# Starting every large on-chip tensor on a multiple of 2048 bytes in a float32r graph-convolution kernel

## The chip, the cores and the metric

The kernel runs on one core of a Trainium2 chip. The metric is the device time of one execution in microseconds, the median of several runs; lower is better.

## The reference

```python
def _L0_gnn_ref(input, A, W):          # x: 8192x128, adj: 8192x8192, W: 128, all float32
    hidden = input * W
    return A @ hidden

x = _layernorm(x + _L0_gnn_ref(x, adj, L0_gnn_W), axis=-1)   # (v - mean) / sqrt(var + 1e-5)
```

The matrix adj is 256 MiB and is read once; everything else is small beside it.

## The kernel before

The host hands adj over as 256 tiles of 128 partitions x 4 chunks x 512 columns (float32, 1 MiB, 8192 bytes in each partition), transposed so that the contraction runs over the partitions. Sixteen tiles make one group, that is 512 rows of the result; there are 16 groups. x arrives as 64 chunks of 128 rows, in 16 loads of four chunks (2048 bytes in each partition).

To get a product close to float32 out of float32r matrix products, every operand is split in two. ScalarE (ACT) copies a tile of `raw` into `a_hi`, rounded to float32r (L189), and VectorE (DVE) makes the rest, `a_lo` = `raw` - `a_hi` (L235). x is split in the same way, by ACT into `x_hi` (L178) and by GpSimd (POOL) into `x_lo` (L224). TensorE (PE) makes 12 matmuls of 512 columns for each tile: four of `x_hi` with `a_hi` (L314), four of `x_lo` with `a_hi` (L319), four of `x_hi` with `a_lo` (L324); the chunks of x are the weights and the chunks of the tile the moving operand. All 192 matmuls of a group add up in one PSUM bank of `sums`.

The first two groups are interleaved tile by tile (`PAIR`), so that each load of x serves two tiles; the 16 loads of x therefore fall into the first 32 tiles. `raw` has 6 slots, `a_hi` and `a_lo` 3 each. The sync engine's queue (SP) issues the loads in order (L140 for x, L148 and L150 for adj); from the seventh tile on it waits until DVE has finished with the slot (`lo_made`).

After a group, ACT scales its sums by W into `yT` (L198), PE turns it in four transposes (L336), DVE adds x into `z` (L241), makes the statistics (L245, L250 and small operations of 4 columns), ACT takes a root (L203), and DVE writes the rows to `o_sb` (L284), which SP stores (L154). For all groups but the last this stands between the tiles of the next group, at fixed distances (`COPY_AFTER` to `STORE_AFTER`).

The tensors in SBUF are laid one behind the other in the order in which the program asks for them, each on the next multiple of 32 bytes. 16384 bytes at the bottom of each partition are reserved, and four small constants take 128 more, so the first tensor begins at byte 16512. This gives, before:

| tensor | first byte | past a multiple of 2048 by |
|---|---|---|
| x_sb, x_hi, x_lo | 16512, 49280, 82048 | 128 |
| w_sb, ident_sb | 114816, 114848 | 128, 160 |
| raw, a_hi, a_lo | 115360, 164512, 189088 | 672 |
| yT, z | 213664, 215712 | 672 |
| o_sb | 218112 | 1024 |

Each slot of `raw`, `a_hi` and `a_lo` is 8192 bytes, each chunk in it 2048; so all chunks of these three begin 672 bytes past a multiple of 2048. A chunk of `x_hi` or `x_lo` is 512 bytes.

Of the kernel before, what the change touches and what calls it, by code (L numbers as in the profile page):

```python
# [5 lines left out]
F32 = mybir.dt.float32  # L6
# [4 lines left out]
P = 128  # L11
ROWS = 512
CHUNKS = 4
EPS = 1e-5


RAW = 6
# [19 lines left out]
def resnorm_program(nc, x, adj, w, ident, out):  # L37
# [9 lines left out]
    BLOCKS = ROWS // P  # L47
# [26 lines left out]
        return CHUNKS + t  # L74

    with ExitStack() as ctx:  # L76
        def sb(name, shape, dt=F32):
            return ctx.enter_context(nc.sbuf_tensor(name, shape, dt))

        def sem(name):  # L80
            return ctx.enter_context(nc.semaphore(name))

        x_sb = sb("x_sb", [P, NC, F])
        x_hi = sb("x_hi", [P, NC, F], F32R)
        x_lo = sb("x_lo", [P, NC, F], F32R)
        w_sb = sb("w_sb", [P, 1])
        ident_sb = sb("ident_sb", [P, P])
        raw = sb("raw", [P, RAW, CHUNKS, ROWS])
        a_hi = sb("a_hi", [P, HI, CHUNKS, ROWS], F32R)
        a_lo = sb("a_lo", [P, LO, CHUNKS, ROWS], F32R)  # L90
        yT = sb("yT", [P, ROWS])
        z = sb("z", [P, BLOCKS, F])
        stats = sb("stats", [P, BLOCKS, 6])
        mean = sb("mean", [P, BLOCKS])
        gap = sb("gap", [P, BLOCKS])
        within = sb("within", [P, BLOCKS])
        var = sb("var", [P, BLOCKS])
        root = sb("root", [P, BLOCKS])
        rstd0 = sb("rstd0", [P, BLOCKS])
        newton = sb("newton", [P, BLOCKS])  # L100
        rstd = sb("rstd", [P, BLOCKS])
        o_sb = sb("o_sb", [P, BLOCKS, F])

        sums = ctx.enter_context(nc.psum_tensor("sums", [P, BANKS, ROWS], F32))
        turned = ctx.enter_context(nc.psum_tensor("turned", [P, BLOCKS, F], F32))
# [122 lines left out]
        def _(vec):  # L228
# [18 lines left out]
            def variance(g):  # L247
                done = g * VEC_STEPS
                for b in range(BLOCKS // 2, BLOCKS):
# [8 lines left out]
                vec.tensor_tensor(gap[:, :], gap[:, :], gap[:, :], ALU.mult).then_inc(vec_step, 1)  # L258
                vec.tensor_scalar(within[:, :], within[:, :], 1.0 / F, EPS, ALU.mult, ALU.add)\
                   .then_inc(vec_step, 1)  # L260
# [109 lines left out]
```

## Time and profile before

| | |
|---|---|
| time, median of 3 runs | 746.7 us (746.68 to 746.86) |
| the profiled execution's own time | 746.91 us |
| its span, first to last instruction | 745.1 us |
| PE matmuls, busy share of the span | 98% |
| DVE, ACT, POOL, busy share | 86%, 69%, 6% |
| DMA, mean over the span | 372 GB/s |

The span is what the profile's rows divide; the 1.8 us between it and the execution's time lie before the first instruction and after the last. A matmul is shown longer than the distance to the next one, because matmuls overlap; what counts for the time is that distance. Matmul records are few per cent short, so counts of a window can be one or two too low.

### The profile page before, as it was taken

How to read it: one execution, taken by the hardware profiler on the slowest of the kernel's cores; microseconds unless marked ns; L12 is line 12 of the kernel's file. 1: busy time of each engine (PE TensorE's matmuls, PEld its weight loads, DVE VectorE, ACT ScalarE, POOL GpSimd, SP SyncE). 2: the span in 40 equal slices, each digit the busy share in tenths (PEclk: the TensorE clock that was granted, in tenths of full speed). 3: DMA queues.
4: the chain of work that ended last, by engine and by line, in shares of the span. 5: the costliest groups of instructions: out<-in, count | busy, mean ns of one | idle time of the engine just before them, and what ended most of it. 6: DMA issues, size and time to landing. Idle time of an engine off the chain costs nothing.

```text
span 745.1 us, 8081 instructions
## 1 busy us (share of the span) xinstructions
PE 730.1 (98%) x3136; PEld 583.1 (78%) x3136; DVE 643.7 (86%) x579; ACT 512.7 (69%) x309; POOL 45.9 (6%) x20
## 2 busy tenths in 40 slices
PE   6999999999999999999999999999999999999995
PEld 4777778888888888888888888888888888888884
DVE  3888889998897988989898898988979889898985
ACT  5777877676766667676676766767666676766762
POOL 2555410000000000000000000000000000000000
PEclk9999999999999999999999999999999999999999
DMA  8999999999999999999999999999999999999970
GB/s 325 419 416 417 418 420 421 419 381 382 388 350 405 348 405 387 343 411 353 395 364 372 398 343 415 364 385 365 365 413 357 383 367 369 413 349 390 368 294 15
DMA packets 42374, 277.42 MB, mean 372 GB/s; under 512 B 4832, under 2 KB 5216, under 8 KB 9696
## 3 DMA queue, kind: packets, MB, share of 16 engines
q1 hardware_dynamic: 42336, 276.91, 95.6%
q8 instruction: 24, 0.39, 0.2%
q14 instruction: 14, 0.11, 0.0%
HBM read 272.70 MB, written 4.19 MB: 372 GB/s over the span
## 4 chain that ended last, share of the span: by engine, by line
PE 88%; DMA 8%; DVE 2%; ACT 1%; SPq 0%; issue 0%; DVEq 0%; ACTq 0%
PE sums L324 29%; PE sums L319 29%; PE sums L314 29%; DMA raw<-adj_l 8%; DVE a_lo L235 1%; ACT a_hi L189 1%; PE turned L336 1%; SPq L148 0%; DVE o_sb L284 0%; DVE z L241 0%; ACT yT L198 0%; DVE stats L245 0%; DVE stats L250 0%; SPq L140 0%; DVEq L76 0%
## 5 line engine op out<-in xcount | busy, mean ns | idle before, releaser
L235 DVE TENSOR_TENSOR a_lo<-raw,a_hi 128x2048 fp32r<-128x2048 f32 (+1 forms) x259 | 586.3, 2276 | 89.7 <-ACT a_hi L189 88.9
L189 ACT ACTIVATE a_hi<-raw 128x2048 fp32r<-128x2048 f32 (+1 forms) x259 | 491.5, 1898 | 189.2 <-PE sums L324 164.7
L314 PE MATMUL sums<-a_hi,x_hi 128*128 128x512 f32 x1024 | 284.2, 399 | 6.9 <-ACT a_hi L189 6.7
L324 PE MATMUL sums<-a_lo,x_hi 128*128 128x512 f32 x1024 | 281.9, 397 | 0.4 <-DVE a_lo L235 0.2
L319 PE MATMUL sums<-a_hi,x_lo 128*128 128x512 f32 x1024 | 280.9, 396 | 0.0
L314 PEld LDWEIGHTS sums<-a_hi,x_hi 128*128 128x128 f32 x1024 | 191.7, 188 | 54.2 <-issue 5.8
L324 PEld LDWEIGHTS sums<-a_lo,x_hi 128*128 128x128 f32 x1024 | 191.5, 188 | 50.4 <-DVE a_lo L235 4.4
L319 PEld LDWEIGHTS sums<-a_hi,x_lo 128*128 128x128 f32 x1024 | 192.7, 188 | 47.2
L224 POOL TENSOR_TENSOR x_lo<-x_sb,x_hi 128x512 fp32r<-128x512 f32 x16 | 45.7, 2857 | 50.6 <-ACT x_hi L178 50.6
L198 ACT ACTIVATE yT<-sums,w_sb 128x512 f32<-128x512 f32 x16 | 11.0, 686 | 17.9 <-PE sums L324 17.9
L284 DVE TENSOR_SCALAR o_sb<-z,mean,rstd 128x128 f32<-128x128 f32 x64 | 17.8, 341 | 0.0
L203 ACT ACTIVATE root<-var 128x4 f32<-128x4 f32 x16 | 3.3, 206 | 19.2 <-DVE var L262 19.2
L241 DVE TENSOR_TENSOR z<-turned,x_sb 128x512 f32<-128x512 f32 x16 | 11.0, 684 | 5.5 <-PE turned L336 5.5
L178 ACT ACTIVATE x_hi<-x_sb 128x512 fp32r<-128x512 f32 x16 | 9.8, 614 | 1.3 <-DMA x_sb<-x_l 1.3
L336 PEld LDWEIGHTS turned<-ident_sb,yT 128*128 128x128 f32 x64 | 7.9, 140 | 3.2 <-ACT yT L198 1.2
L336 PE MATMUL turned<-ident_sb,yT 128*128 128x128 f32 x64 | 9.6, 273 | 0.8 <-ACT yT L198 0.8
L245 DVE BATCH_NORM_STATS2 stats<-z 128x6 f32<-128x128 f32 x32 | 7.8, 286 | 0.6
L250 DVE BATCH_NORM_STATS2 stats<-z 128x6 f32<-128x128 f32 x32 | 7.7, 282 | 0.0
L257 DVE TENSOR_SCALAR mean<-mean 128x4 f32<-128x4 f32 x16 | 2.7, 171 | 0.6
L253 DVE TENSOR_TENSOR mean<-stats 128x4 f32<-128x4 f32 x16 | 2.7, 166 | 0.6
L262 DVE SCALAR_TENSOR_TENSOR var<-gap,within 128x4 f32<-128x4 f32 x16 | 2.6, 164 | 0.5
L271 DVE SCALAR_TENSOR_TENSOR newton<-rstd 128x4 f32<-128x4 f32 x16 | 2.6, 162 | 0.5
(13 smaller groups left out, 19.9 us busy)
## 6 DMA issues: line engine op xcount, KB each, us to landing
raw<-adj_l SPq DMA_DIRECT2D x255, 1024.0 KB, 7.5
x_sb<-x_l SPq DMA_DIRECT2D x16, 256.0 KB, 12.9
out_l<-o_sb SPq DMA_DIRECT2D x15, 256.0 KB, 7.9
raw<-adj_l SPq DMA_DIRECT2D x4, 256.0 KB, 4.6
out_l<-o_sb SPq DMA_DIRECT2D x2, 128.0 KB, 1.7
ident_sb<-ident_l SPq DMA_DIRECT2D x1, 64.0 KB, 7.6
w_sb<-w_l SPq DMA_DIRECT2D x1, 0.5 KB, 6.6
```

Of the source, the lines that this page charges most:

```text
L178: act.activation(x_hi[:, cs], x_sb[:, cs], ACT.Copy).then_inc(x_hi_made, 1)
L189: act.activation(a_hi[:, t % HI, chunks], raw[:, t % RAW, chunks], ACT.Copy)\
L198: act.activation(yT[:, :], sums[:, g % BANKS], ACT.Copy, scale=w_sb[:, 0:1])\
L224: pool.tensor_tensor(x_lo[:, cs], x_sb[:, cs], x_hi[:, cs].bitcast(F32), ALU.subtract).then_inc(x_lo_made, 1)
L235: vec.tensor_tensor(a_lo[:, t % LO, chunks], raw[:, t % RAW, chunks], a_hi[:, t % HI, chunks].bitcast(F32), ALU.subtract).then_inc(lo_made, 1)
L241: vec.tensor_tensor(z[:, :, :], turned[:, :, :], x_sb[:, g * BLOCKS:(g + 1) * BLOCKS], ALU.add).then_inc(vec_step, 1)
L245: vec.bn_stats(stats[:, b], z[:, b]).then_inc(vec_step, 1)
L284: vec.tensor_scalar(o_sb[:, b], z[:, b], mean[:, b:b + 1], rstd[:, b:b + 1], ALU.subtract, ALU.mult).then_inc(rows_made, 1)
L314: pe.matmul(sums[:, bank], x_hi[:, k * CHUNKS + c], a_hi[:, t % HI, c], start=(k == 0 and c == 0), stop=False)
L319: pe.matmul(sums[:, bank], x_lo[:, k * CHUNKS + c], a_hi[:, t % HI, c], start=False, stop=False)
L324: mm = pe.matmul(sums[:, bank], x_hi[:, k * CHUNKS + c], a_lo[:, t % LO, c], start=False, stop=(k == TPG - 1 and c == CHUNKS - 1))
L336: mm = pe.transpose(turned[:, b], yT[:, b * P:(b + 1) * P], ident_sb[:, :])
```

## The change

The helper that allocates the on-chip tensors gets an alignment, 2048 bytes unless another is named. The small tensors are moved behind the large ones and keep 32 bytes. No instruction, wait, queue or order of work is touched; only addresses differ. The first tensor goes from byte 16512 to 18432, `raw`, `a_hi` and `a_lo` to 116736, 165888 and 190464, and everything still fits.

```diff
+LINE = 2048
...
-        def sb(name, shape, dt=F32):
-            return ctx.enter_context(nc.sbuf_tensor(name, shape, dt))
+        def sb(name, shape, dt=F32, align=LINE):
+            return ctx.enter_context(nc.sbuf_tensor(name, shape, dt, align_bytes=align))
...
         x_sb = sb("x_sb", [P, NC, F])
         x_hi = sb("x_hi", [P, NC, F], F32R)
         x_lo = sb("x_lo", [P, NC, F], F32R)
-        w_sb = sb("w_sb", [P, 1])
-        ident_sb = sb("ident_sb", [P, P])
         raw = sb("raw", [P, RAW, CHUNKS, ROWS])
         a_hi = sb("a_hi", [P, HI, CHUNKS, ROWS], F32R)
         a_lo = sb("a_lo", [P, LO, CHUNKS, ROWS], F32R)
         yT = sb("yT", [P, ROWS])
         z = sb("z", [P, BLOCKS, F])
-        stats = sb("stats", [P, BLOCKS, 6])
-        mean = sb("mean", [P, BLOCKS])
...
         o_sb = sb("o_sb", [P, BLOCKS, F])
+        ident_sb = sb("ident_sb", [P, P])
+        w_sb = sb("w_sb", [P, 1], align=32)
+        stats = sb("stats", [P, BLOCKS, 6], align=32)
+        mean = sb("mean", [P, BLOCKS], align=32)
...
```

After it, every chunk of `raw`, `a_hi` and `a_lo` begins on a multiple of 2048, every fourth chunk of `x_sb`, `x_hi` and `x_lo` too, and `yT`, `z`, `o_sb` and `ident_sb` as well.

## Rows read from the trace of the kernel before

**Rows 1.** The page: span, busy time of each engine, granted clock in 40 slices.
```profile
span 745.1 us, 8081 instructions
...
PE 730.1 (98%) x3136; PEld 583.1 (78%) x3136; DVE 643.7 (86%) x579; ACT 512.7 (69%) x309; POOL 45.9 (6%) x20
...
PEclk9999999999999999999999999999999999999999
```

**Rows 2.** The page: the chain that ended last, by engine.
```profile
PE 88%; DMA 8%; DVE 2%; ACT 1%; SPq 0%; issue 0%; DVEq 0%; ACTq 0%
```

**Rows 3.** The chain in order of time, first 100 us: start, duration, what.
```profile
2.58 6.00 DMA raw<-adj_l
...
25.94 1.93 ACT a_hi L189
...
27.96 2.47 DVE a_lo L235
30.45 12.59 DMA raw<-adj_l
...
82.31 1.20 PE sums L324 x4
```

**Rows 4.** The same chain, from 680 us on.
```profile
680.43 0.93 PE sums L314 x4
...
683.23 0.93 PE sums L314 x4
...
732.19 0.93 PE sums L319 x4
...
734.99 0.93 PE sums L319 x4
```

**Rows 5.** Stretches, instructions on sums alone: busy (count) PE, PEld, ACT; clock; DMA.
```profile
16.00:82.31 66.31, 65.88 (x277) 50.64 (x275) 0.00 (x0) 1.00 1.02 418
...
300.00:500.00 200.00, 199.23 (x851) 159.02 (x850) 2.75 (x4) 1.00 0.98 376
```

**Rows 6.** The same view of the last matmuls.
```profile
730.00:736.86 6.86, 6.86 (x30) 5.18 (x28) 0.00 (x0) 1.00 0.00 1
```

**Rows 7.** Stretches, all work: PE, PEld, DVE, ACT, POOL; clock, DMA share, GB/s.
```profile
300.00:500.00 200.00, 200.00 (x867) 160.88 (x866) 177.06 (x160) 138.46 (x80) 0.00 (x0) 1.00 0.98 376
```

**Rows 8.** Waits of the engines: total us, times, longest.
```profile
ACT a_hi L189 <- PE sums L324: 164.7, 193, 1.3
DVE a_lo L235 <- ACT a_hi L189: 88.9, 141, 5.8
```

**Rows 9.** Groups of instructions, each shape apart: count, busy us, mean ns, idle before.
```profile
L235 DVE TENSOR_TENSOR a_lo<-raw,a_hi 128x2048 fp32r<-128x2048 f32 x255 | 583.5, 2301 | 82.5 <-ACT a_hi L189 81.7 <-PE sums L324 0.2
L189 ACT ACTIVATE a_hi<-raw 128x2048 fp32r<-128x2048 f32 x255 | 489.0, 1918 | 186.6 <-PE sums L324 164.7 <-DMA raw<-adj_l 22.0
...
L178 ACT ACTIVATE x_hi<-x_sb 128x512 fp32r<-128x512 f32 x16 | 9.8, 614 | 1.3 <-DMA x_sb<-x_l 1.3
...
L235 DVE TENSOR_TENSOR a_lo<-raw,a_hi 128x512 fp32r<-128x512 f32 x4 | 2.8, 691 | 7.2 <-ACT a_hi L189 7.2
...
L189 ACT ACTIVATE a_hi<-raw 128x512 fp32r<-128x512 f32 x4 | 2.5, 630 | 2.6 <-DMA raw<-adj_l 2.6
```

**Rows 10.** DMA from 742 to 745.2 us; the share is of 16 DMA engines' time.
```profile
DMA packets 288, 0.26 MB, mean 82 GB/s; under 512 B 32, under 2 KB 288, under 8 KB 288
...
q1 hardware_dynamic: 288, 0.26, 23.4%
```

**Rows 11.** DMA from 100 to 150 us.
```profile
DMA packets 2991, 21.01 MB, mean 420 GB/s; under 512 B 332, under 2 KB 332, under 8 KB 460
...
q1 hardware_dynamic: 2988, 20.97, 101.3%
```

**Rows 12.** DMA from 30 to 80 us.
```profile
DMA packets 3829, 20.85 MB, mean 417 GB/s; under 512 B 423, under 2 KB 423, under 8 KB 1574
...
q1 hardware_dynamic: 3826, 20.81, 101.6%
```

More of the change, by code:

```diff
@@ L92, in resnorm_program @@
         z = sb("z", [P, BLOCKS, F])
-        stats = sb("stats", [P, BLOCKS, 6])
-        mean = sb("mean", [P, BLOCKS])
[L95 to L101, printed above, removed]
-        o_sb = sb("o_sb", [P, BLOCKS, F])
+        o_sb = sb("o_sb", [P, BLOCKS, F])
+        ident_sb = sb("ident_sb", [P, P])
+        w_sb = sb("w_sb", [P, 1], align=32)
+        stats = sb("stats", [P, BLOCKS, 6], align=32)
+        mean = sb("mean", [P, BLOCKS], align=32)
+        gap = sb("gap", [P, BLOCKS], align=32)
+        within = sb("within", [P, BLOCKS], align=32)
+        var = sb("var", [P, BLOCKS], align=32)
+        root = sb("root", [P, BLOCKS], align=32)
+        rstd0 = sb("rstd0", [P, BLOCKS], align=32)
+        newton = sb("newton", [P, BLOCKS], align=32)
+        rstd = sb("rstd", [P, BLOCKS], align=32)
         sums = ctx.enter_context(nc.psum_tensor("sums", [P, BANKS, ROWS], F32))
```

## The prediction

> **What bounds the kernel now.** I read the page first. TensorE's matmuls fill 98% of the span, and its granted clock stays at the upper level of 2.4 GHz throughout; the other engines have idle time [rows 1]. Busy time alone would not prove a bound, because matmuls overlap, so the chain of waits comes next: 88% of it is PE and 8% DMA [rows 2]. In order of time it shows two stages. Up to 82.31 us the chain runs through transfers: DMA first, then over and over a tile's ACT copy, its DVE subtraction, and a DMA piece of some 12 us that the slot freed by this subtraction has let go [rows 3]. From 82.31 us it is matmul behind matmul until the last one. There a tile's first four matmuls start at 680.43 and the next tile's at 683.23 us, so a tile costs PE 2.80 us and a matmul 2.80 / 12 = 233.3 ns [rows 4].
>
> The windows confirm that split. In the middle of the kernel the DMA share is 0.98 and the rate 376 GB/s, in the first stage 1.02 and 418 GB/s [rows 5]: in the middle the transfers wait for buffers, at the start they are what is short. By how much they are short can be read from PE: in the 66.31 us from 16.00 to 82.31 it starts 277 matmuls, which at its own pace would take 277 x 0.2333 = 64.6 us. So the whole first stage, once it is under way, loses only 1.7 us to the transfers.
>
> One more thing the reader should see: at the very end no data moves (DMA share 0.00) [rows 6], and a tile there still takes 734.99 - 732.19 = 2.80 us [rows 4]. PE's pace is the same with the DMA engines at work and with them idle, so it does not come from transfers that use the same memory.
>
> ACT and DVE are covered. In 200 us of the middle, which at 2.80 us are some 71 tiles, DVE is busy 177.06 and ACT 138.46 us [rows 7], so per tile DVE has 22.9 / 71 = 0.32 us to spare and ACT 0.87 us. ACT waits for PE, not the other way round, and DVE for ACT [rows 8].
>
> **The change part by part.** No instruction goes, comes or moves, so the sum has only four terms: what other addresses do to the matmuls, to the ACT and DVE instructions, to the transfers, and to the small work at the end.
>
> Matmuls. 3072 of them at 233.3 ns are 716.7 us, nearly all of the span, with no cover. One nanosecond on each is 3.07 us. The trace has no matmul at another address to compare with, so I bound it. On the gain side the limit is the next bound: a tile's 1.049 MB at the 420 GB/s of a full queue [rows 11] takes 2.50 us, 0.30 us less than PE's 2.80; over the about 224 tiles behind the first two groups that is at most 67 us. On the loss side no row gives an end; I take the smallest step, one clock of 2.4 GHz (0.417 ns) per matmul, 1.3 us, as its unit. I take zero: a matmul walks through 2048 bytes in a row, where it begins changes at most how the first and the last bytes are fetched, and the engines whose rows can be compared show no such thing (next).
>
> ACT and DVE. The 128x2048 subtraction takes 2301 ns, the 128x512 one 691 [rows 9]: 1610 ns for 1536 more elements, 1.05 ns each. ACT's copy gives (1918 - 630) / 1536 = 0.84 ns each. Both are straight lines over chunks that begin 672 bytes past a multiple of 2048. ACT also makes the 128x512 copy of x, which begins 128 past one, in 614 ns against 630 for the adj chunk [rows 9]. So two different starts are 16 ns apart, and 16 ns is my bound for the effect in either direction. On a tile it would be hidden by the 0.32 and 0.87 us of spare time; if DVE lost over 0.32 us a tile, 14% of its 2301 ns, it would become the bound, and nothing in the rows is near that. Value: zero.
>
> Transfers. I fit the cost of a packet by bytes and by number. The last two stores are 288 packets of 0.262 MB and keep the 16 DMA engines busy for 23.4% of 3.2 us, 11.98 us in all [rows 10]; these read `o_sb`, which already begins on a multiple of 1024. The stretch of nearly pure tile loads has 2988 packets, 20.97 MB and 101.3% of 50 us x 16, 810.4 us [rows 11]. Both together give 37.6 us per MB and 7.4 ns per packet. For the stretch from 30 to 80 us, where 1574 - 423 = 1151 of the packets are the 2048-byte ones of x [rows 12], this predicts 20.81 x 37.6 + 3826 x 0.0074 = 810.8 us; the row says 101.6%, 812.8 us. The surplus of 2.0 us is 1.7 ns per x packet, in which the roundings of the shares (0.4 us each) have a large part. So the rows leave a small extra cost for these transfers possible but don't need one. Its value is capped: cheaper transfers give back at most what PE lost to them, 1.7 us. Dearer ones cost in that stage only, where 1% of its 79.7 us (2.58 to 82.31 [rows 3]) is 0.8 us; behind it a tile may take 2.80 instead of 2.50 us. I take zero here too, and keep the 1.7 us for the range.
>
> Against this value stands a rule of the Trainium skill ("DMA: Bandwidth & Descriptors", section "How a descriptor splits into AXI transactions"): a transfer is cut at multiples of 256 bytes, and one that starts between two of them pays for the bytes ahead of its start as well. A tile's load begins 160 bytes past such a multiple, an x load 128, so by that page two tiles and their x load would pay for 448 bytes on top of 18432, 2.4%; my estimate from it is 1.9 us over the stage, of which 1.7 us could show. The page speaks of reads, these are writes, and no run here shows it yet.
>
> The end. From the last matmul's end the ACT copy, transposes, DVE steps and stores have no cover, but they are a handful of instructions of the same kinds; at 16 ns each that is below 0.2 us.
>
> The sum: 746.9 us of the profiled execution and nothing off or on. The shown runs' median is 746.7 us, 0.2 below that execution, and I predict the median: **746.7 us**. Runs of this kernel agree well within 0.2%, 1.5 us, which I take for the least difference that tells.
>
> **The rivals.**
> *Cheaper transfers* (0.10). Loads that start on a round address take less DMA time, the first stage goes at PE's pace, and the later stages, where PE is the bound, keep theirs. For it: the stage is full (share 1.02), and the surplus on x packets. Against it: that surplus is no larger than the reading error allows. Time: 746.7 - 1.7 = 745.0 us at most, just over the least difference; half of this case would stay below it. By the skill's rule on transactions it would be this case.
>
> *Faster matmuls* (0.05). If a chunk that begins off a round address costs PE an extra fetch, all 3072 gain. One clock each gives 745.4, four give 741.6 us, and the transfers stop it at 680. For it: no cover at all. Against it: ACT and DVE, which read the same chunks, show a pure per-element rate.
>
> *Slower matmuls* (0.07), the case on the other side. While a matmul streams a chunk, PE reads the next weights (512 bytes of `x_hi` or `x_lo`). Before, chunk and weights begin 672 and 128 bytes past a multiple of 2048, 544 apart; afterwards every fourth weight begins at the chunk's own place and the others a whole number of 512 bytes on. If equal places get in each other's way, each weight load holds up the stream. It decides from 1.5 us / 3072 = 0.49 ns a matmul; two clocks give 749.3, ten 759.5 us. Against it: `raw`, `a_hi` and `a_lo` already begin at one and the same place, and DVE, which reads two of them and writes the third, still goes at 1.05 ns an element.
>
> **How the numbers follow.** No difference has 0.78. Faster by over 0.2% is half of the cheaper transfers and the faster matmuls, 0.05 + 0.05 = 0.10; slower 0.07; the rest, 0.83, is within 0.2%. The likeliest case alone would lie in 746.2 to 747.2 us. The range goes down to the end of the cheaper transfers, 744.9, and up to one clock per matmul, 748.0; what it leaves out is most of the two cases in which matmuls change, about 1 in 10.
>
> **What would show it.** If I am right, four matmuls of the chain stay at 0.93 us, ACT's and DVE's means at 1918 and 2301 ns within 10 ns, and the chain still leaves the transfers near 82 us. Cheaper transfers show as a rate above 420 GB/s at a share of 1.02 in the first 100 us, an earlier end of the DMA part of the chain and about 284 instead of 277 matmuls in that window. A changed matmul shows in the 0.93 us, everywhere alike. I am wrong above all if that figure moves: a single per cent of it is 7 us.

## The result and the profile after

The changed kernel takes **728.08 us** (727.81 to 728.23, 4 runs) against 746.78 us (746.68 to 747.12, 4 runs): a ratio of 0.9748, with a 95% interval from 0.9732 to 0.9765. That is 18.7 us faster, where no difference was predicted and the range ended at 744.9. The profiled execution took 727.81 us. Its line numbers are those of before plus 3.

The page, first the span and then the busy time of each engine:

```profile
span 726.0 us, 8081 instructions
...
PE 710.4 (98%) x3136; PEld 583.0 (80%) x3136; DVE 642.0 (88%) x579; ACT 513.0 (71%) x309; POOL 46.2 (6%) x20
```

Beside [rows 1] PE's busy time has fallen by 19.7 us, DVE's by 1.7 us, and the other engines are within 0.3 us of before. The chain in order of time, where it leaves the transfers, and from 660 us on:

```profile
75.86 1.93 ACT a_hi L192
...
77.88 2.78 DVE a_lo L238
...
80.71 1.20 PE sums L327 x4
```
```profile
660.14 0.91 PE sums L317 x4
...
662.86 0.91 PE sums L317 x4
```

A tile now costs PE 2.72 us instead of 2.80 [rows 4], a matmul 226.7 instead of 233.3 ns, and the first stage ends at 80.71 instead of 82.31 us [rows 3]. The stretches show both: first the instructions on sums alone (columns as in [rows 5]), then all work of the middle (as in [rows 7]).

```profile
16.00:82.31 66.31, 65.69 (x282) 51.63 (x281) 0.00 (x0) 1.00 1.02 424
...
300.00:500.00 200.00, 199.23 (x875) 163.76 (x874) 3.45 (x5) 1.00 1.00 389
```
```profile
300.00:500.00 200.00, 200.00 (x891) 165.62 (x890) 179.93 (x154) 143.22 (x82) 0.00 (x0) 1.00 1.00 389
```

In the middle PE starts 875 matmuls in 200 us where it started 851, at the same granted clock, 1.00; in the first stage 282 where it started 277. ACT and DVE take what they took [rows 9]:

```profile
L238 DVE TENSOR_TENSOR a_lo<-raw,a_hi 128x2048 fp32r<-128x2048 f32 x255 | 582.0, 2304 | 65.1 <-ACT a_hi L192 64.7
L192 ACT ACTIVATE a_hi<-raw 128x2048 fp32r<-128x2048 f32 x255 | 489.4, 1920 | 165.9 <-PE sums L327 143.3 <-DMA raw<-adj_l 22.5
```

And the transfers from 30 to 80 us, against [rows 12]:

```profile
DMA packets 3879, 21.19 MB, mean 424 GB/s; under 512 B 430, under 2 KB 430, under 8 KB 1582
...
q1 hardware_dynamic: 3876, 21.15, 101.3%
```

101.3% of 16 x 50 us is 810.4 us for 21.15 MB, 38.3 us per MB; before it was 812.8 / 20.81 = 39.1. The full queue has become 1.9% cheaper. So two things changed at once, PE's pace and the transfers, and both had been set to zero.

### The profile page after: what moved, and what is told of

Its sections match the earlier page's. It is cut to its first block, busy times and chain, and to the rows that moved or that the text cites. A ratio compares the mean times of both kernels' runs of the same rounds, so it can differ in the third digit from the quotient of the medians.

```text
span 726.0 us, 8081 instructions
## 1 busy us (share of the span) xinstructions
PE 710.4 (98%) x3136; PEld 583.0 (80%) x3136; DVE 642.0 (88%) x579; ACT 513.0 (71%) x309; POOL 46.2 (6%) x20
## 4 chain that ended last, share of the span: by engine, by line
PE 88%; DMA 8%; DVE 2%; ACT 1%; SPq 0%; issue 0%; DVEq 0%; ACTq 0%
PE sums L327 29%; PE sums L317 29%; PE sums L322 29%; DMA raw<-adj_l 8%; DVE a_lo L238 2%; ACT a_hi L192 1%; PE turned L339 1%; SPq L151 0%; DVE o_sb L287 0%; DVE z L244 0%; ACT yT L201 0%; DVE stats L248 0%; DVE stats L253 0%; SPq L143 0%; DVEq L79 0%
## 5 line engine op out<-in xcount | busy, mean ns | idle before, releaser
L317 PE MATMUL sums<-a_hi,x_hi 128*128 128x512 f32 x1024 | 277.5, 392 | 7.2 <-ACT a_hi L192 7.2
L327 PE MATMUL sums<-a_lo,x_hi 128*128 128x512 f32 x1024 | 275.8, 391 | 0.8 <-DVE a_lo L238 0.7
L322 PE MATMUL sums<-a_hi,x_lo 128*128 128x512 f32 x1024 | 274.7, 390 | 0.0
L279 DVE SCALAR_TENSOR_TENSOR rstd<-newton,rstd 128x4 f32<-128x4 f32 x16 | 2.6, 163 | 0.6
```

The costliest lines, as they stand in the source:

```text
L317: pe.matmul(sums[:, bank], x_hi[:, k * CHUNKS + c], a_hi[:, t % HI, c], start=(k == 0 and c == 0), stop=False)
L322: pe.matmul(sums[:, bank], x_lo[:, k * CHUNKS + c], a_hi[:, t % HI, c], start=False, stop=False)
L327: mm = pe.matmul(sums[:, bank], x_hi[:, k * CHUNKS + c], a_lo[:, t % LO, c], start=False, stop=(k == TPG - 1 and c == CHUNKS - 1))
```

## The experiments

Theories at the start: **A**, where the moving operand begins decides a matmul's pace. **B**, where the weights begin, or that both begin at one place, decides it. **C**, the gain comes through the transfers. All layouts below run the kernel's instructions unchanged; `pad` allocates bytes that nobody uses. "Distance" is the start of a moving chunk less that of its weights; multiples of 512 drop out of it, because the chunks of x are 512 bytes apart. The kernel of experiment 5 has the small tensors `w_sb` and `ident_sb` last and nothing aligned; experiments 6 to 15 have them last too and start from x, `raw`, `a_hi` and `a_lo` on multiples of 2048, which is what "the changed layout" means below. A diff shows only the lines that matter.

**1. Tiles aligned, x not.**
```diff
-        raw = sb("raw", [P, RAW, CHUNKS, ROWS])
+        raw = sb("raw", [P, RAW, CHUNKS, ROWS], align=2048)
```
(`a_hi` and `a_lo` follow behind it on multiples of 2048.)

> raw, a_hi and a_lo begin on multiples of 2048, x_sb, x_hi and x_lo stay 128 past one. Theory A (the moving operand's start costs PE an extra line, the weights' does not): a matmul falls from 233.3 to 226.7 ns and the time to about 728 us. Theory B (what matters is where the weights lie, or that weights and moving operand lie at the same place): a matmul stays at 233 ns, 745 to 747 us. Theory C (the gain comes through the transfers into raw): 728 us, since raw is aligned here too.

Measured: 745.22 us, ratio 0.9977 (0.9968 to 0.9987). The chain in order of time still has 2.80 us from one tile's first four matmuls to the next one's:
```profile
500.27 0.93 PE sums L317 x4
...
503.07 0.93 PE sums L317 x4
```
With the moving operands exactly where the changed kernel has them, the matmuls gain nothing. A falls, and so does C as the cause of the whole gain; 1.8 us of it are here.

**2. x aligned, tiles not.**
```diff
-        x_sb = sb("x_sb", [P, NC, F])
+        x_sb = sb("x_sb", [P, NC, F], align=2048)
...
+        pad("gap0", 128)      # keeps raw, a_hi and a_lo 672 past a multiple
```


> x_sb, x_hi and x_lo begin on multiples of 2048, raw, a_hi and a_lo stay 672 past one. Theory A: a matmul stays at 233.3 ns, 746 to 747 us. Theory B in the form that the weights' own place counts: 226.7 ns, about 728 us; in the form that both must agree: 233 ns, 747 us. Theory C: 746 to 747 us.

Measured: 748.72 us, ratio 1.0025 (1.0015 to 1.0035), a little slower than before. The same view of it, a tile in 2.81 us:
```profile
500.38 0.94 PE sums L328 x4
...
503.19 0.94 PE sums L328 x4
```
The weights' own place does not do it either. Its transfers from 30 to 80 us are better than before all the same, although `raw` is as far past a multiple of 2048 as it was:
```profile
DMA packets 3855, 21.06 MB, mean 421 GB/s; under 512 B 425, under 2 KB 425, under 8 KB 1574
...
q1 hardware_dynamic: 3852, 21.02, 101.4%
```

**3. Only raw aligned.**
```diff
-        raw = sb("raw", [P, RAW, CHUNKS, ROWS])
+        raw = sb("raw", [P, RAW, CHUNKS, ROWS], align=2048)
+        pad("gap0", 672)      # ahead of a_hi
```


> Only raw begins on a multiple of 2048, so only the transfers of adj write to, and ACT and DVE read from, a round address; a_hi and a_lo stay 672 past one, x 128. Theory A: a matmul stays at 233.3 ns; if the transfers have an effect of their own, the first stage ends about 1.6 us earlier, so 745 us, else 746.7. Theory B: the same. Theory C: 728 us.

Measured: 745.44 us, ratio 0.9979 (0.9969 to 0.9989). Its transfers from 30 to 80 us are those of the changed kernel:
```profile
DMA packets 3878, 21.19 MB, mean 424 GB/s; under 512 B 430, under 2 KB 430, under 8 KB 1582
...
q1 hardware_dynamic: 3875, 21.15, 101.3%
```
A tile still takes 2.80 us. So 1.6 us of the 18.7 is the transfers' part:
```profile
500.81 0.93 PE sums L318 x4
...
503.61 0.93 PE sums L318 x4
```

**4. Thirty-two bytes ahead of raw.**
```diff
         ident_sb = sb("ident_sb", [P, P])
+        pad("gap0", 32)
         raw = sb("raw", [P, RAW, CHUNKS, ROWS])
```


> The kernel before with 32 unused bytes ahead of raw, so that raw, a_hi and a_lo begin 704 past a multiple of 2048: a multiple of 64, not of 128 or 256. Theory A with a line of 64 bytes (16 of the 32-bit columns, and the matmul lost 16 clocks of 2.4 GHz, 6.7 ns): a matmul falls to 226.7 ns and the time to 728 us, or 729.7 if the transfers need 256. Theory A with a line of 128 bytes or more, theory B and theory C: 233 ns, 746 to 747 us.

Measured: 735.11 us, ratio 0.9845 (0.9831 to 0.986), which no theory had as stated. From the chain, 2.75 us a tile:
```profile
500.26 0.92 PE sums L318 x4
...
503.01 0.92 PE sums L318 x4
```
Thirty-two unused bytes take 12 us off. The tiles lie less roundly here than in experiment 1 and PE is faster, so each operand's own place cannot be the rule; their distance can. Taken within 256 bytes (a period that experiments 6 to 8 test) it was 32 before (672 - 128 = 544), 128 in experiment 1, 160 in experiment 2, 64 here, and 0 in the changed kernel. This became theory **D**; against it stands **E**, that each operand must begin on a multiple of at least 256 by itself.

**5. Half of the change: the small tensors last, nothing aligned.**
```diff
-        w_sb = sb("w_sb", [P, 1])
-        ident_sb = sb("ident_sb", [P, P])
...
         o_sb = sb("o_sb", [P, BLOCKS, F])
+        ident_sb = sb("ident_sb", [P, P])
+        w_sb = sb("w_sb", [P, 1])
```


> One half of the change alone: the small tensors go behind the large ones, and nothing is aligned; x_sb, x_hi, x_lo, raw, a_hi and a_lo then all begin 128 past a multiple of 2048. Theory D (what counts for a matmul is the distance between its moving operand and its weights within 512 bytes, here 0 as in the changed kernel): 226.7 ns a matmul, about 729 us, short of 728.1 only by the transfers, which stay jittery. Theory E (each operand must begin on a round address by itself, at least 256): 233 ns, 745 to 747 us.

Measured: 729.57 us, ratio 0.9769 (0.9755 to 0.9784): 17.1 us without any alignment. A tile takes 2.72 us, while the transfers stay as they were (418 GB/s at 101.6%), and the chain leaves them only at 99.03 us; a faster PE is short of data for longer.
```profile
500.39 0.91 PE sums L322 x4
...
503.11 0.91 PE sums L322 x4
```
```profile
99.03 1.19 PE sums L327 x4
```
```profile
DMA packets 3834, 20.88 MB, mean 418 GB/s; under 512 B 423, under 2 KB 423, under 8 KB 1575
...
q1 hardware_dynamic: 3831, 20.84, 101.6%
```
E falls. 17.1 us here and 1.6 us of experiment 3 make up the 18.7.

**6, 7, 8. x and raw on multiples of 2048, a_hi and a_lo 512, 256 and 128 past one.**
```diff
+        pad("gap0", 512)      # 256 in 7, 128 in 8; ahead of a_hi
```


> x tensors and raw on multiples of 2048, a_hi and a_lo 512 past one. Theory D with a period of 512: as the changed kernel, 226.7 ns and 728 us; with a period of 2048: the weights of another chunk agree, which makes no difference over four chunks, 728 us as well. Theory E with a line of 512 or less: 728 us; with 2048: 233 ns, 745 us.

> x tensors and raw on multiples of 2048, a_hi and a_lo 256 past one. Theory D with a period of 512: 229 to 234 ns, 735 to 747 us; with a period of 256: 226.7 ns, 728 us. Theory E with a line of 256: 728 us.

> x tensors and raw on multiples of 2048, a_hi and a_lo 128 past one: the mirror image of the first experiment, in which x was 128 past and the tiles on a multiple (233.7 ns, 745.2 us). Theory D: 229 to 234 ns, 735 to 746 us, and 728 us only if the period were 128, which the first experiment speaks against. Theory E: with a line of 128 it would be 728 us, with 256 or more 745 us.

Measured: 727.88 us (ratio 0.9751, 0.9735 to 0.9767), 728.35 us (0.9753, 0.9739 to 0.9768) and 745.57 us (0.9982, 0.9973 to 0.9992). The stretch from 300 to 500 us, instructions on sums alone, for 6, 7 and 8 in turn:
```profile
300.00:500.00 200.00, 199.23 (x876) 163.71 (x875) 3.45 (x5) 1.00 0.99 391
```
```profile
300.00:500.00 200.00, 199.23 (x875) 163.71 (x875) 3.46 (x5) 1.00 0.98 389
```
```profile
300.00:500.00 200.00, 199.23 (x851) 159.23 (x850) 2.77 (x4) 1.00 0.97 377
```
The period is 256 bytes, and 128 costs the matmuls' whole gain, from whichever side it is made (experiment 1).

**9. x_lo alone off by 128.**
```diff
+        pad("gap0", 128)
         x_lo = sb("x_lo", [P, NC, F], F32R)
```


> The changed layout with x_lo alone moved to 128 past a multiple of 2048; x_hi, raw, a_hi and a_lo stay on one. Theory D: only the loads of x_lo as weights are off, 4 of 12, so about a third of the loss comes back: a third of 3072 x 6.7 ns, 6.8 us, 735 us. Within it: if the collision is between the streaming of a matmul and the loading of the next weights, the lengthened steps are the last x_hi matmul on a_hi and the first three of x_lo; if a matmul pays for its own weights, they are the four of x_lo. A theory in which any one operand off its place slows all: 745 us.

Measured: 737.32 us, ratio 0.9871 (0.9857 to 0.9886): 9.2 us above the changed kernel, more than the third of the loss that was expected. The chain shows roughly which matmuls pay:
```profile
503.19 0.91 PE sums L318 x4
504.11 0.94 PE sums L323 x4
505.04 0.91 PE sums L328 x4
```
The four on x_lo are long, but a group of four in the chain is too coarse to choose between the two readings. From the starts of all matmuls between 300 and 650 us I took the median distance to the next start, for each of a tile's twelve steps (no matmul is missing: 3072 on `sums` and 64 transposes make up the x3136 of the page). Six steps are long, not four. Experiment 13 was made to settle it, and stands beside it:

```
ns to the next start      x_hi on a_hi       x_lo on a_hi       x_hi on a_lo
before                  234 231 231 235    234 231 235 234    234 231 235 234
changed kernel          227 227 227 227    227 227 227 227    227 227 227 227
9:  x_lo off by 128     227 227 227 232    241 232 231 233    231 227 227 227
13: a_lo off by 128     232 232 231 227    227 227 227 227    234 224 237 229
```

**10. raw alone 256 past a multiple of 2048.**
```diff
+        pad("gap0", 256)
         raw = sb("raw", [P, RAW, CHUNKS, ROWS])
-        a_hi = sb("a_hi", [P, HI, CHUNKS, ROWS], F32R)
+        a_hi = sb("a_hi", [P, HI, CHUNKS, ROWS], F32R, align=2048)
```


> The changed layout with raw alone moved to 256 past a multiple of 2048. If transfers need a multiple of 256: as the changed kernel, 424 GB/s in the stretch from 30 to 80 us and 728 us. If they need more (512 or 2048): 418 GB/s there and 729.6 us, as with all tensors 128 past.

Measured: 727.97 us, ratio 0.9747 (0.9731 to 0.9763), 424 GB/s:
```profile
DMA packets 3879, 21.20 MB, mean 424 GB/s; under 512 B 429, under 2 KB 429, under 8 KB 1581
...
q1 hardware_dynamic: 3876, 21.16, 101.4%
```
So a multiple of 256 is enough for the loads into `raw`; 128 past one (experiment 5, 418 GB/s), 160 (before, 417) and 192 (experiment 4, 417) are not. The place of the x loads is less clear: 128 past, it costs nothing visible once `raw` is well placed (experiment 3, 424), while x aligned beside an ill-placed `raw` gave part of the gain (experiment 2, 421). Why, stays open.

**11, 12. The changed layout with a_hi and a_lo 192 and 32 past.**
```diff
+        pad("gap0", 192)      # 32 in 12; ahead of a_hi
```


> The changed layout with a_hi and a_lo 192 past a multiple of 2048. Theory D with a period of 256: a distance of 192, the mirror of the 64 that gave 229.4 ns a matmul. If only the size of the distance counts: 229.4 ns and about 733.5 us (735.1 less the 1.6 of the transfers); if its sign counts too: anything from 227 to 238 ns.

> The changed layout with a_hi and a_lo moved by 32 bytes, the least that the allocator gives; the distance to the weights within 256 bytes is then 32, as in the kernel before. Theory D: a matmul goes back to 233.3 to 233.7 ns and the time to 745.0 us, although all else is as in the changed kernel. A theory by which the operands' own places matter more: well below that, 728 to 740 us.

Measured: 745.67 us (ratio 0.999, 0.998 to 0.9999) and 745.68 us (0.9987, 0.9978 to 0.9996). Experiment 12 sums it up: the changed layout with two tensors moved by 32 bytes gives back 17.6 us. Its chain has 2.80 us a tile again:
```profile
499.89 0.93 PE sums L323 x4
...
502.69 0.93 PE sums L323 x4
```

**13. a_lo alone off by 128.**
```diff
+        pad("gap0", 128)
         a_lo = sb("a_lo", [P, LO, CHUNKS, ROWS], F32R)
```


> The changed layout with a_lo alone 128 past a multiple of 2048: the counterpart of moving x_lo alone, which lengthened six steps of a tile, from the last x_hi matmul on a_hi to the first on a_lo. If a matmul's stream collides with the loading of the next weights and two steps more pass until the rhythm is back: the four matmuls on a_lo and the first two of the next tile are long, the last of x_lo is not. If a matmul pays for its own weights and disturbs one step ahead: the last of x_lo is long too. Either way 736 to 738 us.

Measured: 735.42 us, ratio 0.9846 (0.9831 to 0.986), a little under what was expected.
```profile
502.76 0.92 PE sums L318 x4
503.68 0.91 PE sums L323 x4
504.59 0.93 PE sums L328 x4
```
The step table above decides, because only one of the two readings fits both of its last rows. The last x_lo step keeps its 227 ns, so a matmul on an ill-placed operand does not slow the one ahead of it; in experiment 9 the step ahead of the first x_lo matmul was long (232 ns), because the weights loaded while it streams are the ill-placed ones. What disturb each other, then, are a matmul's stream and the load of the *next* weights. After the ill-placed pairs two or three more steps are long before the even rhythm returns. That weights are loaded one matmul ahead can also be seen in the changed kernel's timeline; weight loads and matmuls from 300 us on:
```profile
300.47 0.87 PEld L322 LDWEIGHTS sums<-a_hi,x_lo 128*128 128x128 f32 x4
```
```profile
300.69 1.07 PE L322 MATMUL sums<-a_hi,x_lo 128*128 128x512 f32 x4
```
The load runs 0.22 us, one matmul, ahead.

**14, 15. Distance 64 and -64, made anew.**
```diff
+        pad("gap0", 64)       # 14: ahead of a_hi; 15: ahead of x_sb, the tiles on multiples of 2048
```
(In 15 two more pads bring the place ahead of this one to a multiple of 2048.)

> The changed layout with a_hi and a_lo 64 past a multiple of 2048: distance 64 as in the kernel with 32 unused bytes ahead of raw, but x and raw on multiples. If the signed distance within 256 bytes is all that counts: 229 to 229.5 ns a matmul and 733.5 us (735.1 less the 1.6 of the transfers). If places by themselves count beside it: another figure.

> The changed layout with the three x tensors 64 past a multiple of 2048 and the tiles on one: a distance of -64, which is 192 within 256 bytes. If the signed distance counts: 233.7 ns and 745.7 us, as with the tiles 192 past. If its size counts, or its place from the weights' side: 229 ns and 733.5 us.

Measured: 733.58 us (ratio 0.9819, 0.9803 to 0.9836) and 745.63 us (0.9986, 0.9977 to 0.9995). Experiment 14 repeats experiment 4 with everything else elsewhere, and experiment 15 repeats experiment 11 from the weights' side. The distance counts with its sign, and in the mean pace nothing else of the places shows: layouts with the same distance and other places agree within 0.1 ns. Worked out from the matmul starts between 300 and 650 us (mean distance to the next, the waits at a group's end in it):

```
distance mod 256   ns per matmul   seen in
  0                227.3           changed kernel, 5, 6, 7, 10
 32                233.7           before, 3, 12
 64                229.4           4, 14
128                233.7           1, 8
160                234.7           2
192                233.7           11, 15
```

## Why the prediction was wrong

The bound was read rightly. PE sets the end from the first stage on, and the long DVE and ACT instructions neither changed by more than 3 ns nor set the time. Even the sensitivity was right: "one nanosecond on each is 3.07 us". The matmuls became 6.4 ns shorter (233.7 to 227.3); where the chain of experiment 5 leaves the transfers, at 99.03 us, that kernel and the one before have both started 368 matmuls, and the 2704 left are worth 2704 x 6.4 ns = 17.3 us, against 17.1 measured there.

**The step that failed is the term of the matmuls, taken as zero** because where a matmul begins "changes at most how the first and the last bytes are fetched" and "the engines whose rows can be compared show no such thing". It measured 6.4 ns a matmul, 17.1 us. The first reason looked at one operand alone, and ACT and DVE were the wrong witnesses: PE has two instructions under way at a time, a stream and the load of the next weights, and in these runs the distance between what the two read set its pace; nothing that ACT or DVE does shows that. That *raw*, *a_hi* and *a_lo* lay at one place modulo 2048 said nothing about x against the tiles, the relation of PE's operands that the change altered.

The rival "slower matmuls" named the right pair and, with 544 bytes, the right distance, and had the sign wrong: equal places are the good case. The rival "faster matmuls" named the right direction with a mechanism that experiment 1 refutes. Both were cut off from the range for want of a row, yet the trace of before held a hint that I passed over. Behind the last subtraction no engine but PE is at work and the DMA share is 0.00 [rows 6], and four matmuls still follow the last four after 0.93 to 0.94 us:
```profile
730.52 2.29 DVE L235 TENSOR_TENSOR a_lo<-raw,a_hi 128x2048 fp32r<-128x2048 f32 x1 [0.51 <-ACT a_hi L189]
...
733.90 1.09 PE L314 MATMUL sums<-a_hi,x_hi 128*128 128x512 f32 x4
...
734.83 1.09 PE L319 MATMUL sums<-a_hi,x_lo 128*128 128x512 f32 x4
...
735.77 1.09 PE L324 MATMUL sums<-a_lo,x_hi 128*128 128x512 f32 x4
736.89 0.69 ACT L198 ACTIVATE yT<-sums,w_sb 128x512 f32<-128x512 f32 x1 [6.48 <-PE sums L324]
```
So the pace did not come from the accesses of ACT, DVE or the transfers; what was left was PE with its own operands. When the layout of just these changes, that is no ground for a zero.

**The term of the transfers, also taken as zero, measured 1.6 us** in experiment 3, where PE's pace is as before, as its cap of 1.7 supposes: raw alone gives 424 instead of 417 GB/s. So the rival "cheaper transfers" came true beside the larger effect. The 1.7 ns surplus per x packet was no evidence either way, because the loads that served as the base were themselves ill placed. The Trainium skill ("DMA: Bandwidth & Descriptors", section "How a descriptor splits into AXI transactions") had the direction and the step: a multiple of 256 is enough, 128 or 160 past one is not, and the page speaks of reads where these are writes. The prediction's estimate from it, 2.4%, stands beside the measured 1.9%, but that it came so near is in part luck: the estimate counts the x loads too, and `raw` alone gives the whole 1.9% (experiment 3); x alone gives 1.2% (experiment 2); and `raw` 128 past costs as much as 192 past (39.0 us per MB in experiments 5 and 4).

On the matmuls the measurement goes against what one would read out of a page: the Trainium skill ("SBUF — State Buffer", section "Who interferes with whom") calls PE's port for the moving operand and that for weight loads independent. No port was observed here, so what makes the two disturb each other stays open; but by their places they cost up to 7.4 ns a matmul (234.7 against 227.3).

## What to carry to other kernels

Where PE is the bound with float32r operands, place the weights and the moving operand at the same byte modulo 256 (0 and 128 were equally good; shown for weights of 128x128 and 512 columns): here 544 bytes of small tensors between the two families cost 17 us of 747, and moving them behind was enough. Put the destinations of large loads on multiples of 256 as well (1.6 us here). When only addresses change, ask which pairs of accesses run at the same time and how their distance changes; a per-element rate of another engine says nothing about that.

## What was not expected of the hardware

The step times are discrete and periodic: at a distance of 128 steps of 237 and 229 ns alternate (experiments 1 and 8), at 64 three steps of 226, 229 and 232 ns follow one another (4 and 14). A single step of 224 ns, shorter than the best steady one, occurs in experiment 13. Distance 64 costs 2 ns a matmul, 192 costs 6. Why they differ, and what sets the 226.7 ns at distance 0, stays open; distances of 96 and 224, and those that are no multiple of 32, were not tried.
